# A fused convolution, attention and mixture-of-experts block: last batch's values formed a step earlier, a table load and two dummy products moved, tail additions joined

### Which function is being tuned?

```python
x = x + conv(gn(x))                 # queries, keys, values by 1x1 products; sigmoid(q k) weights the values
t = to_tokens(x)                    # 4 batches x 256 tokens, 128 channels
t = t + attn(ln(t))                 # 8 heads of 16, softmax over the batch's 256 tokens
# feed-forward with routing, z = ln(t), 16 experts, 4 for each token, hidden size 1365
def swiglu(x, w1, w2, w3):
    a = x @ w1
    return a * sigmoid(a) * (x @ w2) @ w3
out = swiglu(z, sw1, sw2, sw3)      # the shared expert, all tokens
for e in range(16):
    out = out + swiglu(z, w1[e], w2[e], w3[e]) * weights[..., e:e + 1]
x = from_tokens(t + out)
```

### What was edited?

The values of batch 3 (`values(3)` on TensorE and VectorE) leave the beginning of step 5 for the end of step 4. With that, the down products of step 5 stand ahead of its prefixes and of the next logits, as in steps 4, 6 and 7. In step 4 the small silu activation that has the table loaded stands ahead of the copy of the transposed tile and of the queries and keys. Early on, two dummy products stand ahead of the first prefixes. In the tail, the sums of tiles 4 to 6 and of tile 7 are added in one instruction.

```diff
--- before.py
+++ after.py
@@ -619,14 +619,15 @@
                 shares(i - 2)
                 if i == 3:
                     conv_alpha(3)
-                if i <= 4:
+                if i == 3:
+                    norm_tile_T(i - 1)
+                act.activation(table_out[:, 2 * i:2 * i + 1], group_mean[:, 0:1], ACT.Silu)
+                if i > 4:
+                    filler_silu(f)
+                if i > 3:
                     norm_tile_T(i - 1)
                 if i == 4:
                     queries_keys(3)
-                act.activation(table_out[:, 2 * i:2 * i + 1], group_mean[:, 0:1], ACT.Silu)
-                if i > 4:
-                    filler_silu(f)
-                    norm_tile_T(i - 1)
                 rows_copied(i - 1)
                 if i <= 4:
                     filler_silu(f)
@@ -972,11 +973,6 @@
                     maxima(4)
                     norm(2)
                     conv_values(3)
-                elif i == 5:
-                    values(3)
-                    places(3)
-                    maxima(6)
-                    filler_sum(FFN_AT[4])
                 else:
                     filler_sum(FFN_AT[i - 1])
                     places(i - 2)
@@ -1001,6 +997,8 @@
                 filler_hidden(f + 4)
                 residual(i)
                 filler_hidden(f + 5)
+                if i == 4:
+                    values(3)
                 route(i - 1)
                 norm(i)
                 if i == 3:
@@ -1053,10 +1051,9 @@
             for k in range(NG):
                 shared_hidden(NT - 1, k)
             output_sums(slice(0, NT // 2), 0)
-            output_sums(slice(NT // 2, NT - 1), 1)
             shared_sum(NT - 1)
             dve.wait_ge(d_acc, NT)
-            output_sums(slice(NT - 1, NT), 1)
+            output_sums(slice(NT // 2, NT), 1)
             for b in (2,):
                 dve.wait_ge(p_oT, b + 1)
                 dve.tensor_copy(outT[:, b * N:(b + 1) * N], FIN[b]).then_inc(d_oT, 1)
@@ -1370,8 +1367,8 @@
             logits_T(2)
             project(1)
             norm_T(2)
+            busy(2, bank[5])
             prefixes(0)
-            busy(2, bank[5])
             logits(3)
             queries_keys(2)
             attend(2)
@@ -1389,19 +1386,15 @@
                     conv_queries(3)
                     pe.wait_ge(d_V, 3)
                     conv_keys(3)
-                elif i == 5:
-                    pe.wait_ge(d_t2, 5)
-                    values(3)
                 else:
+                    if i == 5:
+                        pe.wait_ge(d_V, 4)
                     filler_downs(FFN_AT[i - 1])
                 if i == 4:
                     norm_T(3)
                 prefixes(i - 2)
                 if i + 1 < NT:
                     logits(i + 1)
-                if i == 5:
-                    pe.wait_ge(d_V, 4)
-                    filler_downs(FFN_AT[4])
                 if i == 3:
                     conv_values(3)
                     conv_scores(3)
@@ -1432,6 +1425,9 @@
                 filler_up(f + 4)
                 project(i)
                 filler_up(f + 5)
+                if i == 4:
+                    pe.wait_ge(d_t2, 5)
+                    values(3)
             shared_up_one(BIG0, 0)
             pe.wait_ge(d_t2, NT)
             filler_downs(FFN_AT[NT - 1])
@@ -1491,7 +1487,7 @@
 
 
             for b in range(B):
-                pe.wait_ge(d_fin, 1 if b < B // 2 else 3)
+                pe.wait_ge(d_fin, 1 if b < B // 2 else 2)
                 for t in range(TPB):
                     ins = pe.transpose(FIN[b][:, t * P:(t + 1) * P], acc[:, b * TPB + t, :], ident[:])
                 ins.then_inc(p_oT, 1)
```

### Where does the old version spend its time?

One profiled execution on the slowest core, in us unless ns is written; L12 is line 12 of the kernel. 1 busy time (PEld: TensorE's weight loads), 2 busy tenths in 40 slices (PEclk: granted clock), 3 DMA queues, 4 the chain that ended last, 5 costly groups with the idle time before them and its releaser, 6 DMA issues.

```text
span 473.2 us, 12499 instructions
## 1 busy us (share of the span) xinstructions
PE 457.6 (97%) x4439; PEld 440.3 (93%) x4440; DVE 196.9 (42%) x549; ACT 158.0 (33%) x354; POOL 158.6 (34%) x379
## 2 busy tenths in 40 slices
PE   7989899899999999999999999999999999999997
PEld 6868688789999999999999999999999999999996
DVE  3757876657763233232332323233232332323233
ACT  2243565736651223222222322223232222322222
POOL 7141174353653123323232322323323232332321
PEclk9999999989999999999999999999999999999999
DMA  5999950000011114316111188581113498611103
GB/s 134 410 385 358 356 169 14 23 20 13 25 36 36 16 17 123 92 21 191 21 17 17 17 277 250 180 252 17 17 17 118 106 313 244 192 19 22 16 11 96
DMA packets 48250, 55.08 MB, mean 116 GB/s; under 512 B 4425, under 2 KB 42850, under 8 KB 47714
## 3 DMA queue, kind: packets, MB, share of 16 engines
q1 hardware_dynamic: 40618, 49.54, 31.7%
q0 software_dynamic: 6928, 4.82, 7.2%
q10 hardware_dynamic: 680, 0.39, 0.3%
HBM read 40.29 MB, written 14.45 MB: 116 GB/s over the span
## 4 chain that ended last, share of the span: by engine, by line
PE 90%; DVE 4%; DMA 2%; ACT 2%; issue 1%; SPq 0%; POOL 0%; POOLq 0%; DVEq 0%; ACTq 0%
PE bank L1172 22%; PE lg L1165 16%; PE lg L1166 16%; PE bank L1166 6%; PE bank L1165 6%; PE bank L1210 3%; PE bank L1199 3%; PE bank L1200 2%; PE bank L1278 2%; PE lg L1235 2%; PE lg L1257 1%; PE bank L1113 1%; PE bank L1454 1%; PE bank L1151 1%; DMA xa<-in_x_dram 1%
## 5 line engine op out<-in xcount | busy, mean ns | idle before, releaser
L1165 PE MATMUL lg<-xT,wb 128*128 128x128 f32 x656 | 127.2, 276 | 0.7 <-issue 0.7
L1166 PE MATMUL lg<-xT,wb 128*128 128x128 f32 x656 | 126.9, 275 | 0.0
L580 ACT ACTIVATE silu<-lg 128x512 f32<-128x512 f32 x88 | 52.4, 597 | 221.2 <-PE lg L1166 221.2
L888 DVE TENSOR_TENSOR hid<-silu,lg 128x512 f32<-128x512 f32 x88 | 60.5, 688 | 129.3 <-ACT silu L580 129.1
L1172 PE MATMUL bank<-wb,hid 128*128 128x128 f32 (+1 forms) x902 | 107.4, 275 | 0.0
L1172 PEld LDWEIGHTS bank<-wb,hid 128*128 128x128 f32 (+1 forms) x902 | 103.9, 192 | 0.0
L1165 PEld LDWEIGHTS lg<-xT,wb 128*128 128x128 f32 x656 | 99.6, 192 | 1.2 <-issue 0.9
L1166 PEld LDWEIGHTS lg<-xT,wb 128*128 128x128 f32 x656 | 99.6, 192 | 0.0
L472 POOL DMA_INDIRECT sums_by_token<-yout,row_u x41 | 64.2, 1566 | 90.7 <-DVE yout L1045 90.7
L1045 DVE TENSOR_SCALAR yout<-bank,w_cur 128x128 f32<-128x128 f32 x41 | 14.4, 351 | 91.3 <-PE bank L1172 59.3
L1165 PE MATMUL bank<-xT,wb 128*128 128x128 f32 (+1 forms) x246 | 47.4, 274 | 0.0
(11 more groups left out here) (223 smaller groups left out, 544.3 us busy)
## 6 DMA issues: line engine op xcount, KB each, us to landing
wb<-in_L_ffn_w_dram SPq DMA_DIRECT2D x32, 682.5 KB
wb<-in_L_ffn_w_dram SPq DMA_DIRECT2D x16, 640.0 KB
rows_by_expert<-zk SPq DMA_DIRECT2D x4, 2080.0 KB, 15.0
xin<-rows_by_expert SPq DMA_DIRECT2D x42, 65.0 KB, 1.8
sb<-in_L_ffn_sw_dram SPq DMA_DIRECT2D x2, 682.5 KB
wb<-in_L_ffn_w_dram SPq DMA_DIRECT2D x16, 42.5 KB
sums_by_token<-yout,row_u POOLq DMA_INDIRECT x41, 3.3
sb<-in_L_ffn_sw_dram SPq DMA_DIRECT2D x1, 640.0 KB
```

Source lines behind the costliest of these rows:

```text
L580: return act.activation(silu[0:rows, chunks[0]:chunks[-1] + 1, :].rearrange("p k t -> p (k t)"), GA[k][0:rows, :], ACT.Silu)
L888: return dve.tensor_mul(hid[0:rows, lo:hi, :].rearrange("p k t -> p (k t)"), silu[0:rows, lo:hi, :].rearrange("p k t -> p (k t)"), GB[k][0 ...
L1165: pe.matmul(GA[k][0:rows, at:at + P], u1[:, c0:c0 + rows], rhs, start=True, stop=True)
L1166: ins = pe.matmul(GB[k][0:rows, at:at + P], u2[:, c0:c0 + rows], rhs, start=True, stop=True)
```

### How fast was the old version?

| what | value |
|---|---|
| median of 3 runs | 474.92 us (473.3 to 475.01) |
| profiled execution, its own time | 475.01 us |
| its span | 473.2 us |
| mean granted TensorE clock | 0.996 |
| TensorE busy | 457.6 us (97%), 4439 matmuls |
| VectorE, ScalarE, GpSimd busy | 196.9, 158.0, 158.6 us |
| share of TensorE in the chain that ended last | 90% |
| steps 3 to 7 | about 59 to 132 us |
| ScalarE idle ahead of its copy of the transposed tile 3, at 82.36 us | 1.94 us |

### What was expected?

TensorE was taken to set the pace around the change. The reordering's net 2.9 us, 0.7 from the table load and 0.4 from dummy products sum to 4.0, taken as 3.9: 471.0 us, range 469.6 to 472.8.

### What happened to the run time?

The edit saved 0.73% of the run time.

The changed kernel takes 471.23 us, the median of 20 runs (470.95 to 473.41), against 474.97 us before, also of 20 runs (473.3 to 477.05): 3.74 us less, ratio 0.9927 with a 95% interval of 0.9914 to 0.994. The profiled execution took 471.24 us, and its span is 469.5 us against 473.2. The granted clock is 0.999 on average, against 0.996. Thirteen of the 20 runs after took 470.95 to 471.39 us and seven 472.65 to 473.41 us, at the same mean clocks (0.998 to 1.0); what makes the seven longer stays open.

The account below looks back on a forecast made before the run.

Parts of the forecast that it names:

- The sixth step's stretch: TensorE in the sixth overlapped step: given the seventh's order, 9.2 us should become 5.2, so 4.0 us shorter.
- The values' cost at the end of the fifth step: Values moved there wait for the residual and take their own time, so the sixth step begins 1.1 us later.
- The table load: Fifth step: silu load moved into ScalarE's idle 1.94 us removes TensorE's 0.71 us wait for hidden rows; 0.7 us gained.
- The feared second load for the identity activations: Fifth step: silu table not serving identity activations, two more loads (2.6 us) ahead of the fillers, 475.8 us; no separate chance.
- The dummy products: In the front: two dummy products move into the 0.48 us wait for the routing counts; 0.4 us gained.
- The tail: Joined tail additions make the last addition longer and the one ahead of it vanish; 0 gained.
- The step that was too simple: Sixth step: with the idle stretch gone, the low granted clock (0.68 in 5.30 us) was expected to go too.
- The step that did not hold: Behind the overlapped steps: nothing waits for a transfer, so the summed 4.0 us should reach the end; 3.9 taken.

### Why was the prediction right?

The forecast was 471.0 us in a range of 469.6 to 472.8, faster by over 0.5% with a chance of 0.86. The time fell from 474.97 to 471.23 us.

**The main cause** is that the last batch's values left the beginning of the sixth of the overlapped attention steps, so that there TensorE's down products of the shared expert fill the time in which ScalarE takes the exponentials. With the values moved and the order changed, and nothing else, the kernel took 472.48 us against 475.13 us, 2.65 us of the whole 3.74. Some 1.2 us of this is waiting (472.4 us in its usual run, against 473.6 us in the runs of the kernel before at full clock), and the rest is that TensorE's clock no longer fell: all ten runs had a mean clock of 1.0, where 29 of 31 of the kernel before had 0.995 or 0.996. The new order needs the values out of the way: with the down products put ahead but the values left at the beginning of the step, TensorE waited 1.62 us for VectorE to read the values from the shared bank, and the ratio to the kernel before was 0.9994 (0.9968 to 1.0019). Values moved without the new order, and the new order with VectorE reading the values ahead of its routing work, were not run.

**The sixth step's stretch, forecast 4.0 us shorter.** From the transposed logits to the first up product it fell from 9.05 to 5.18 us, 3.87 us. The forecast took the seventh step, which has this work in the right order, as its measure; this is what made the number good.

**The values' cost at the end of the fifth step, forecast 1.1 us.** It was 1.18 us: the stretch between the last up product and the transposed logits went from 0.32 to 1.50 us, 0.47 us of it a wait for the residual.

**The table load, forecast 0.7 us.** The load of the silu table moved into idle time of ScalarE, and the fifth step became 0.68 us shorter in the changed kernel. The feared second load for the identity activations, with which the forecast came to 475.8 us, did not come: after the load at 80.10 us ScalarE ran them at 82.18 and 83.09 us, and the first filler silu at 85.37 us, with no other load between. The Trainium skill, "ScalarE: Activation LUTs", section "Table sets: the hidden batching unit", says that cheap functions such as copy and identity are in every set; by that rule the second load could not come, and the trace agrees.

**The dummy products, forecast 0.4 us.** Two products whose results nobody uses moved ahead of the first prefix products, which wait for the routing counts. It was 0.54 us, from 2.28 to 1.74 us; they filled all of the wait for the routing counts. The term was a little undersized.

**The tail, forecast 0.** From TensorE's last down products to its last transposes it was 3.75 us before and 3.73 us after: the addition of four tiles takes 0.69 us in place of 0.29, and the one ahead of it no longer holds back the last shared sum.

The parts sum to 3.9 us (3.87 - 1.18 + 0.68 + 0.54), and 3.76 us reached the end of the traces; 0.21 us of the difference lies ahead of everything that was changed.

**The step that was too simple is the clock.** The forecast expected the low clock to go with the idle stretch. In that it was borne out, but an idle stretch does not bring the low clock in every execution. With only the table load moved, TensorE was busy for 2.53 of the 3.90 us, as before, and the profiled run kept a clock of 1.00 behind it. Of 50 runs of the kernel before, timed beside the others, 43 had a mean clock of 0.995 or 0.996 and seven 0.998 to 1.0; these seven took 473.4 to 473.8 us, and 29 of the 43 took 474.8 to 475.8 us (the other 14, 476.6 to 477.3 us, for a reason that stays open). Of the 80 runs of all kernels that keep an idle stretch there, 62 had a mean clock of 0.995 or 0.996; of the 50 in which it is filled, by down products or by dummy ones, three had. The mean of a run does not say where in it the clock was low, but the 0.68 in 5.3 of 473.2 us makes just 0.996. The low clock thus costs about 1.5 us in the runs where it comes, and of the 3.74 us about 2.4 are won at equal clock (471.0 to 471.4 us in the usual run after, against 473.4 to 473.8). The Trainium skill, "TensorE: Matmul & The Clock Gate", section "What's actually happening", calls the warm-up at a kernel's start run-variable, because the activity monitor runs free of the kernel. The runs of one kernel split in the same way here, in a stretch in its middle.

**The step that did not hold** is that nothing behind these steps waits for a transfer. Already in the kernel before, the chain that ended last goes through GpSimd's last scatter (3.23 us from 461.76 us) and the load of the summed rows (3.21 us from 465.44 us). It cost nothing, because these transfers start behind the last routed rows' products and so came earlier with them (the scatter at 458.02 us in place of 461.76); in the changed kernel that chain goes through TensorE's last down products instead. Where the idle stretch was only filled with dummy products, transfers took the gain: with six small ones TensorE waited 0.78 us for the first routed rows, and the load at the end took 3.78 us, with two wide ones 3.93 us.

### What carries over to other kernels?

When the same step exists twice in a trace in two orders, the good one is the best measure of what mending the bad one gives. Look for what forces the bad order (here a bank shared by values and down products): moving only the work that hides the wait moved the wait elsewhere, and the gain came when the obstacle went too. Put work that is ready ahead of a wait, and put table loads where an engine idles. Dummy products in an idle stretch can give back what the low clock costs there, here 1.5 us at best, but not the wait itself. Compare runs at equal mean clock before time is put down to waiting or to the clock.

### What did the runs show of the hardware?

- One kernel fell to a lower clock in one stretch in most executions and not in others. Its profiled run shows 0.68 on average in 5.3 us, between full speed (2.4 GHz) and the lower level (1.2 GHz), after TensorE was busy for 2.54 of 3.90 us; the down products took 3.73 us there against 2.72 us at full clock. After 2.53 of 3.90 us the clock was 0.68 with only the two early dummy products moved and 1.00 with only the table load moved, and it was 1.00 after 2.28 of 3.90 us with the order alone changed.
- Adding six small products on TensorE, 1.35 us of work in idle time, won 1.5 us at once and nothing at the end: 475.46 us against 475.13. The time from the last scatter's start to the load behind it grew by 1.0 us, and the load of the summed rows at the end by 0.6 us. Two wide products with about the same busy time lost only in that last load (0.7 us) and took 474.34 us. So two kernels that differ only in such fillings can differ by a microsecond in places that the edit doesn't touch. The traces are one of each kernel, and the mechanism isn't shown.
